# Two feed-forward stages joined into one pass, with the first products two chunks ahead

## The chip, the cores and the metric

The kernel runs on one core of one Trainium2 chip. TensorE multiplies matrices and writes to PSUM; VectorE, ScalarE and GpSimd (in the profile DVE, ACT and POOL) do the elementwise work; SP issues most of the transfers. The metric is the time of one execution in microseconds (us).

## What is computed

The whole reference is a chain of four layers on `x` of 2 x 2048 tokens with 512 features. The change touches the end of the third (a gated feed-forward part) and the fourth (an expert chosen per batch entry, with a layer norm behind it):

```python
x = x + (ctx @ Wo + bo)
h = _ln(x) * g2 + beta2
ff = _gelu2(h @ W1 + b1) @ W2 + b2        # _gelu2(x) = x * sigmoid(1.702 * x)
x = x + ff
...
Wi_b = Wi[expert_idx]                      # one expert of 8 for each batch entry
h = gelu(einsum('bsh,bhi->bsi', x, Wi_b) + bi_b, approximate=False)
o = einsum('bsi,bih->bsh', h, Wo_b) + bo_b
r = o + x
y = (r - mu) * rsqrt(var + 1e-12)
return y * g_b + be_b
```

Both hidden layers are 2048 wide. Everything is float32: each product is made of three matmuls in a reduced format, high x high, low x high and high x low, after each operand was split into a high part (a cast) and the low rest (a subtraction).

## The kernel before

The stages run one after the other (constants, embedding, projections, attention, `mix`, the gate's `feed`, the experts' `feed`), with `pass_done` between them: it clears the semaphores and holds all engines at a barrier. The last two stages are two calls of `feed(..., experts)`; names in the profile begin with `fd_` for the gate and `ex_` for the experts.

`feed` works on 8 groups of 512 tokens (`NG = 8`, `GT = 4` tiles of 128), four groups per batch entry (`GB = 4`). A group is 16 chunks of 128 hidden features (`FC = 16`). The order on every engine is written out by hand in its `body`:

- TensorE: `first(g, n, fc + 1)` (12 matmuls into one of two PSUM buffers `fp`), then `second(g, fc)` (12 matmuls into four accumulators `acc`). In the expert stage `turn` transposes one token tile of the next group after chunks 4 to 7. The first product of chunk 0 of the next group comes ahead of the last second product.
- ScalarE: `activate` (sigmoid or GELU) reads `fp`; `high` makes the high part of the next group's tokens; once per expert group it takes the square root for the layer norm, which changes its function table twice.
- VectorE: `split` (for the gate first the product with the sigmoid, L1623, then the cast L1626 and the subtraction L1628 that make the hidden values `hid`, two buffers of each), `low` for the tokens, and at the group's end `epilogue`: four sums of accumulator and residual (L1635), and for the experts statistics (L1644, L1646), reciprocal (L1649) and normalising (L1652) of all four tiles. All of `epilogue` lies between the split of chunk 0 and that of chunk 1 of the next group.
- GpSimd: `residual` adds the output bias to `res` (L1451), `finish` multiplies by gamma and adds beta, tile by tile (L1458, L1461), and `refill` loads and splits a new set of weights, in four quarters of each of the two matrices. A quarter of the first matrix may be overwritten when the last group's first products of its four chunks are done, one of the second when the second products are. The weights of batch entry 0's expert are filled in during the gate's last group, those of entry 1's during the fourth expert group.
- SP: per group the next tokens (L1399 or L1402), the next residual (L1437, when the sums have read `res`), and then the store of `o_t` (L1439), for which it waits until GpSimd or VectorE has finished it.

## Time and profile before

| | us |
|---|---|
| median of 3 runs | 4773.61 |
| lowest, highest | 4760.84, 4785.14 |
| the profiled execution | 4764.65 |
| its span (first to last instruction) | 4763.0 |
| TensorE busy in the span | 4263.3 (90%) |
| VectorE, GpSimd, ScalarE busy | 2777.4, 2642.4, 2202.2 |

The span is 1.65 us less than the execution's own time, and that execution is 9.0 us below the median. The busy shares are means over stages with different limits: attention ends at about 60% of the span, `mix` ends at about 3118 us, the gate stage runs from there to 3866, the expert stage to the end at 4763. "Granted clock" is the share of TensorE's full clock of 2.4 GHz that the chip allowed; the other level is 1.2 GHz.

### The profile page before, as it was taken

To read this page: it belongs to the slowest core of one execution; us is meant where nothing else is said; L and a number is where in the kernel's file an instruction comes from. 1 tells how busy PE (TensorE), PEld (TensorE's weight loads), DVE (VectorE), ACT (ScalarE), POOL (GpSimd) and SP (SyncE) were. 2 spreads that over 40 slices of the span, in tenths; PEclk is the share of its full clock that TensorE was granted. 3 is DMA by queue.
4 is the path that set the end of the run, shared out by engine and by line. 5 is a ranking of instruction groups with operands and counts; after the bars stand their busy time and mean duration, and the time that the engine had idled before them with its cause. 6 is when DMAs were issued, how large, how long until landed. Compare 5 with 4: busy or idle time off the path is not lost. (4 is left out here: it accounts for less than half of the span.)

```text
span 4763.0 us, 102492 instructions
## 1 busy us (share of the span) xinstructions
PE 4263.3 (90%) x36474; PEld 3354.3 (70%) x36474; DVE 2777.4 (58%) x5394; ACT 2202.2 (46%) x3132; POOL 2642.4 (55%) x999
## 2 busy tenths in 40 slices
PE   4687997989999999999999897789999958997997
PEld 1345875878788787878778786667777747776776
DVE  5454336878788787878778786634444423332333
ACT  4331115878788787878778785311111101111111
POOL 2042007989999998999989896710000151136112
PEclk9587998999999999999999998889999979998998
DMA  6345659898998989898998985711000130112000
GB/s 240 132 159 192 226 190 331 307 310 317 306 331 308 331 309 320 315 316 322 294 311 314 310 310 200 257 65 53 26 26 33 51 93 19 41 51 79 26 27 27
DMA packets 336644, 937.96 MB, mean 197 GB/s; under 512 B 43413, under 2 KB 141717, under 8 KB 266903
## 3 DMA queue, kind: packets, MB, share of 16 engines
q1 hardware_dynamic: 327030, 904.76, 55.1%
q0 software_dynamic: 9504, 31.99, 2.1%
q8 instruction: 39, 0.64, 0.1%
q14 instruction: 71, 0.57, 0.0%
HBM read 808.70 MB, written 127.93 MB: 197 GB/s over the span
## 5 line engine op out<-in xcount | busy, mean ns | idle before, releaser
L896 POOL TENSOR_TENSOR unit<-unit,mask 128x2048 f32<-128x2048 f32 x512 | 2084.6, 4151 | 411.0 <-DMA unit<-in_bias 355.4
L1045 DVE CUSTOM_DVE_ANT_0 unit<-score_ps,unit 128x1024 f32<-128x1024 f32 x1024 | 1213.1, 1222 | 458.3 <-PE score_ps L917 397.3
L988 ACT ACTIVATE unit<-unit,neg_max 128x2048 f32<-128x2048 f32 x512 | 1027.8, 2007 | 19.2 <-DVE neg_max L1052 19.2
L932 PE MATMUL turn_ps<-eye,unit 128*128 128x128 f32 x8192 | 1014.4, 278 | 1.2 <-ACT probs_t L995 0.9
L932 PEld LDWEIGHTS turn_ps<-eye,unit 128*128 128x128 f32 x8192 | 919.7, 143 | 108.7 <-issue 48.6
L995 ACT COPY probs_t<-turn_ps 128x512 f32<-128x512 f32 x1280 | 719.4, 584 | 341.2 <-PE turn_ps L932 341.2
L917 PE MATMUL score_ps<-k_stack,q_stack 128*128 128x512 f32 x2048 | 627.4, 428 | 115.6 <-DMA k_stack<-k_dram 96.8
L951 PE MATMUL out_ps<-probs_t,v_tile 128*32 128x128 f32 x16384 | 553.0, 276 | 0.4 <-ACT inv_t L1001 0.4
L917 PEld LDWEIGHTS score_ps<-k_stack,q_stack 128*128 128x128 f32 x2048 | 350.6, 191 | 272.0 <-issue 221.6
L1059 DVE COPY probs_t<-turn_ps 128x512 f32<-128x512 f32 x768 | 520.1, 684 | 13.0 <-PE turn_ps L932 12.6
L951 PEld LDWEIGHTS out_ps<-probs_t,v_tile 128*32 128x32 f32 x16384 | 416.5, 109 | 86.3 <-issue 86.3
L1529 PE MATMUL ex_acc<-w,ex_hid 128*128 128x512 f32 x1536 | 395.7, 408 | 40.0 <-DVE ex_hid L1628 40.0
L1517 PE MATMUL fd_fp<-fd_ht,w 128*128 128x512 f32 x1536 | 380.8, 397 | 16.9 <-DVE fd_ht L1610 14.1
L1517 PE MATMUL ex_fp<-ex_ht,w 128*128 128x512 f32 x1536 | 385.5, 400 | 4.2 <-PE ex_acc L1529 2.6
L1451 POOL TENSOR_TENSOR fd_res<-fd_res,fd_b_out 128x2048 f32<-128x2048 f32 x8 | 36.9, 4614 | 634.2 <-DMA fd_res<-x_dram 619.3
L1529 PE MATMUL fd_acc<-w,fd_hid 128*128 128x512 f32 x1536 | 380.1, 396 | 9.1 <-DVE fd_hid L1628 9.1
L1529 PEld LDWEIGHTS ex_acc<-w,ex_hid 128*128 128x128 f32 x1536 | 299.1, 195 | 115.8 <-DVE ex_hid L1628 33.7
L1574 ACT ACTIVATE fd_sig<-fd_fp,fd_gate_b 128x512 f32<-128x512 f32 x128 | 88.0, 688 | 618.8 <-PE fd_fp L1517 618.8
L1458 POOL TENSOR_TENSOR ex_o_t<-ex_o_t,ex_gamma 128x512 f32<-128x512 f32 x32 | 48.3, 1510 | 578.9 <-DVE ex_o_t L1652 578.9
L1517 PEld LDWEIGHTS fd_fp<-fd_ht,w 128*128 128x128 f32 x1536 | 289.1, 189 | 89.3 <-DVE fd_ht L1610 14.5
L1626 DVE CAST ex_hid<-ex_sig 128x512 fp32r<-128x512 f32 x128 | 83.2, 650 | 454.1 <-ACT ex_sig L1570 454.1
L1529 PEld LDWEIGHTS fd_acc<-w,fd_hid 128*128 128x128 f32 x1536 | 288.1, 188 | 81.7 <-DVE fd_hid L1628 10.6
(206 smaller groups left out, 3872.8 us busy)
## 6 DMA issues: line engine op xcount, KB each, us to landing
unit<-in_bias SPq DMA_DIRECT2D x512, 1024.0 KB, 7.1
mask<-mask_dram SPq DMA_DIRECT2D x128, 512.0 KB, 5.0
q_stack<-q_dram SPq DMA_DIRECT2D x512, 64.0 KB, 3.1
k_stack<-k_dram SPq DMA_DIRECT2D x128, 256.0 KB, 15.6
mask_dram<-mask_bf SPq DMA_DIRECT2D x32, 512.0 KB, 3.5
x2t<-x2t_dram SPq DMA_DIRECT2D x16, 1024.0 KB, 7.6
q_dram<-qk_parts SPq DMA_DIRECT2D x32, 512.0 KB, 2.8
k_dram<-qk_parts SPq DMA_DIRECT2D x32, 512.0 KB, 2.7
```

The source lines that it names most:

```text
L896: nc.gpsimd.tensor_tensor(unit[u][:], unit[u][:], mask[r % 2][:], ALU.add).then_inc(unit_masked, 1)
L917: last = mm(at, qst[t][:, h, :], kst[h][:, cols], start=True, stop=True)
L932: last = nc.tensor.transpose(at[:, kk * P:(kk + 1) * P], src[:, keys], keep.eye[:])
L951: last = mm(out_ps[h * DH:(h + 1) * DH, 0:P], vt[:, kt, h * DH:(h + 1) * DH], probs_t[t][:, h, kt, :], start=(kt == 0), stop=(kt == KT - 1))
L988: nc.scalar.activation(unit[u][:], unit[u][:], ACT.Exp, bias=neg_max[:, u:u + 1], accum_out=total[:, t, h:h + 1]).then_inc(exp_done, 1)
L995: nc.scalar.copy(probs_t[t][:, h, j * GRP:(j + 1) * GRP, :].rearrange("p k q -> p (k q)"), turn_ps[idx % T_BANKS][:]).then_inc(turn_free[i ...
L1045: nc.vector.tensor_tensor_reduce(out=unit[u][:, cols], in0=score_ps[half][:], in1=unit[u][:, cols], scale=1.0, scalar=LOWEST, op0=ALU.add, ...
L1059: nc.vector.tensor_copy(probs_t[t][:, h, j * GRP:(j + 1) * GRP, :].rearrange("p k q -> p (k q)"), turn_ps[idx % T_BANKS][:]).then_inc(turn ...
L1517: last = mm(fp[fc % 2][:], keep.w1[w][:, c, fc * P:(fc + 1) * P], ht[n][a][:, c, :], start=(m == 1), stop=(m == 3 * C))
L1529: last = mm(acc[t][:], hid[fc % 2][a][:, tok], keep.w2[w][:, fc, :], start=(fc == 0 and m == 0), stop=(fc == FC - 1 and m == 2))
L1574: nc.scalar.activation(sig[fc % 2][:], fp[fc % 2][:], ACT.Sigmoid, scale=1.702, bias=gate_b[:, fc:fc + 1]).then_inc(gate_ready, 1)
L1626: nc.vector.tensor_copy(hid[fc % 2][0][:], hid32[fc % 2][:]).then_inc(hid_high, 1)
```

## The change

`feeds` takes the place of both calls of `feed`. It runs over 16 groups, 0 to 7 with the gate's weights and 8 to 15 with the experts', with one set of semaphores, one set of buffers and no barrier between. The gate's last group already turns the first expert tokens and makes the experts' first products.

- TensorE makes `first` of chunk fc + 2 ahead of `second` of chunk fc, across group ends too; two first products stand at the very start.
- VectorE's `epilogue` keeps only the four sums, and writes them back into `res`. The statistics of two tiles each follow the splits of chunks 1 and 2 of the next group (`moments`), the root on ScalarE comes after the activation of chunk 3, and one tile each is normalised in chunks 4 to 7.
- `o_t` is gone. SP stores `res`, waits until the store has landed, and only then loads the next residual into it (`store`, `load_res`). In the experts' groups it stores the previous group inside the present one.
- The second refill is divided: the first quarter of both matrices, then `finish` and `residual` of the third and fourth expert group, then the other three quarters. After the fourth group gamma, beta and the output bias of the other expert are loaded by GpSimd into the same buffers.
- At the start all vectors are loaded at once: seven loads instead of two ahead of the first activation.
- The gate writes its product with the sigmoid over the sigmoid (`sig`) instead of into a buffer of its own.

```diff
-def feed(k, i, keep, scr, out, experts):
+def feeds(k, i, keep, scr, out):
...
-        res, o_t = sb("res", [P, GT, D]), sb("o_t", [P, GT, D])
...
+        res = sb("res", [P, GT, D])
...
+                def store(g, ex):
+
+                    if ex:
+                        sp.wait_ge(out_ready, (g - NG) * GT + GT)
+                    else:
+                        sp.wait_ge(acc_taken, g * GT + 2 * GT)
+                    sp.dma_start(tile_of(rows_out, g - NG) if ex else tile_of(scr.x4, g), res[:]).then_inc(out_stored, 16)
+                    sp.wait_ge(out_stored, g * 16 + 16)
...
+                def body(g, n, ex, more):
+                    if more is not None:
                         sp.wait_ge(hid_ready, g * FC + 1)
-                        load_h(sp, g + 1, 1 - n)
-                    sp.wait_ge(acc_taken, g * GT + 2 * GT)
-                    if more:
-                        sp.dma_start(res[:], tile_of(source, g + 1)).then_inc(res_loaded, 16)
-                    sp.wait_ge(out_ready, g * GT + GT)
-                    sp.dma_start(tile_of(dest, g), o_t[:]).then_inc(out_stored, 16)
-                over_pairs(sp, body)
-                sp.wait_ge(out_stored, 16 * NG + 16)
+                        if more:
+                            load_xs(g + 1, range(GT))
+                        else:
+                            load_h(g + 1)
+                    if ex and not (isinstance(g, int) and g == NG):
+                        store(g - 1, True)
+                        load_res(g, True)
...
-                if experts:
-                    with pool.Fori(0, GB - 1) as g:
-                        finish(g)
-                        residual(g + 1)
-                    refill(expert_weights(nc, pool, i, keep, 1), GB)
-                    finish(GB - 1)
-                    residual(GB)
-                    pool.wait_ge(out_ready, GB * GT)
-                    e = pool.value_load(keep.expert[0:1, 1:2], min_val=0, max_val=E - 1)
-                    for t, v in ((gamma, i.gamma), (beta, i.beta)):
-                        pool.dma_start(t[:], v[ds(e, 1)].to_broadcast([P, D])).then_inc(norm_loaded, 16)
-                    pool.wait_ge(norm_loaded, 32)
-                    with pool.Fori(GB, NG - 1) as g:
-                        finish(g)
-                        residual(g + 1)
-                    finish(NG - 1)
...
+                pool.wait_ge(vec_loaded, 16 * N_VEC)
+                residual(0, gate_out)
+                with pool.Fori(1, NG) as g:
+                    residual(g, gate_out)
+                refill(expert_weights(nc, pool, i, keep, 0), NG, range(QUARTERS))
+                residual(NG, expert_out)
+                with pool.Fori(NG, NG + GB - 2) as g:
+                    finish(g)
+                    residual(g + 1, expert_out)
+                second = expert_weights(nc, pool, i, keep, 1)
+                refill(second, NG + GB, range(1))
+                finish(NG + GB - 2)
+                residual(NG + GB - 1, expert_out)
+                refill(second, NG + GB, range(1, QUARTERS))
+                finish(NG + GB - 1)
+                pool.wait_ge(res_ready, NG + GB)
+                pool.wait_ge(out_ready, GB * GT)
+                e = pool.value_load(keep.expert[0:1, 1:2], min_val=0, max_val=E - 1)
+                for t, v in ((gamma, i.gamma), (beta, i.beta), (expert_out, i.be)):
+                    pool.dma_start(t[:], v[ds(e, 1)].to_broadcast([P, D])).then_inc(norm_loaded, 16)
+                pool.wait_ge(norm_loaded, 48)
+                residual(NG + GB, expert_out)
+                with pool.Fori(NG + GB, ALL - 1) as g:
+                    finish(g)
+                    residual(g + 1, expert_out)
+                finish(ALL - 1)
...
+                def body(g, n, ex, more):
+                    for fc in range(FC):
+                        if fc + 2 < FC:
+                            first(g, n, ex, fc + 2)
+                        elif more is not None:
+                            first(g + 1, 1 - n, more, fc + 2 - FC)
+                        second(g, ex, fc)
+                        if more and fc in TURN_AT:
+                            turn(g + 1, fc - TURN_AT[0])
+                for fc in range(2):
+                    first(0, 0, False, fc)
...
+                        if ex and fc == 2 and not (isinstance(g, int) and g == NG):
+                            deviations(g - 1)
+                    if more is None:
+                        deviations(g)
...
+                def moments(g, ts):
+                    link = Link(dve, own, base=2 * ts[0], per=2 * GT, at=g - NG)
+                    for t in ts:
+                        dve.wait_ge(acc_taken, g * GT + GT + t + 1)
+                        link(nc.vector.bn_stats(stats[:], res[:, t]))
+                        dve.sem_inc(idle_v, 1)
+                        link(nc.vector.bn_aggr(mv[:, t], stats[:]))
+                    if ts[-1] == GT - 1:
                         dve.sem_inc(var_ready, 1)
...
+                        if ex and not (isinstance(g, int) and g == NG):
+                            if fc < 2:
+                                moments(g - 1, (2 * fc, 2 * fc + 1))
+                            if fc == 4:
+                                invert(g - 1)
+                            if 4 <= fc < 4 + GT:
+                                normalise(g - 1, fc - 4)
...
```

On VectorE, at the end of an expert group inside the loop, before; `ex_acc` are the accumulators, the last row is the split of the next group's chunk 1:

```order
L1635 TENSOR_TENSOR ex_o_t<-ex_acc,ex_res 128x512 x4
L1644 BN_STATS ex_stats<-ex_o_t 128x6
L1646 BN_AGGR ex_mv<-ex_stats 128x2
L1644 BN_STATS ex_stats<-ex_o_t 128x6
L1646 BN_AGGR ex_mv<-ex_stats 128x2
L1644 BN_STATS ex_stats<-ex_o_t 128x6
L1646 BN_AGGR ex_mv<-ex_stats 128x2
L1644 BN_STATS ex_stats<-ex_o_t 128x6
L1646 BN_AGGR ex_mv<-ex_stats 128x2
L1649 RECIPROCAL ex_rstd<-ex_std 128x4
L1652 TENSOR_SCALAR ex_o_t<-ex_o_t,ex_mv,ex_rstd 128x512 x4
L1626 CAST ex_hid<-ex_sig 128x512
```

The same place in the changed kernel, where `ff_` stands for both stages:

```order
L1656 TENSOR_TENSOR ff_res<-ff_acc,ff_res 128x512 x4
L1648 CAST ff_hid<-ff_sig 128x512
L1650 TENSOR_TENSOR ff_hid<-ff_sig,ff_hid 128x512
L1662 BN_STATS ff_stats<-ff_res 128x6
L1664 BN_AGGR ff_mv<-ff_stats 128x2
L1662 BN_STATS ff_stats<-ff_res 128x6
L1664 BN_AGGR ff_mv<-ff_stats 128x2
L1648 CAST ff_hid<-ff_sig 128x512
L1650 TENSOR_TENSOR ff_hid<-ff_sig,ff_hid 128x512
L1662 BN_STATS ff_stats<-ff_res 128x6
L1664 BN_AGGR ff_mv<-ff_stats 128x2
L1662 BN_STATS ff_stats<-ff_res 128x6
```

The split of chunk 1 (CAST, TENSOR_TENSOR) has moved from behind the whole layer norm to right behind the four sums; the statistics stand between the splits of chunks 1, 2 and 3.

On TensorE, at the change from the gate to the experts, before; the barrier stands where the two branches are, the transposes of `ex_xs` are the experts' first tokens:

```order
L1529 MATMUL fd_acc<-w_0,fd_hid 128x512 x2
L1529 MATMUL fd_acc<-w_1,fd_hid 128x512
L1412 UNCONDITIONAL_BRANCH
L1493 UNCONDITIONAL_BRANCH
L1503 MATMUL ex_tp<-eye,ex_xs 128x128 x16
L1517 MATMUL ex_fp<-ex_ht,w_0 128x512 x2
L1517 MATMUL ex_fp<-ex_ht,w_1 128x512
```

In the changed kernel, in chunk 4 of the gate's last group:

```order
L1544 MATMUL ff_acc<-w_0,ff_hid 128x512 x2
L1544 MATMUL ff_acc<-w_1,ff_hid 128x512
L1516 REGISTER_ALU
L1517 REGISTER_ALU
L1519 MATMUL ff_tp<-eye,ff_xs 128x128 x4
L1527 REGISTER_ALU
L1532 MATMUL ff_fp<-ff_ht,w_0 128x512 x2
L1532 MATMUL ff_fp<-ff_ht,w_1 128x512
```

The transposes of the experts' first tile now stand between a second product of the gate and its next first product, and there is no branch of a barrier after the gate's last second product.

## Rows read from the trace of the kernel before

In the windows the columns are: stretch, its length, busy us (and instructions) of PE, PEld, DVE, ACT and POOL, granted clock, share of the DMA engines, GB/s.

**Rows 1.** windows of the gate and expert stages (columns in the sentence above)
```profile
3130.00:3865.00 735.00, 722.09 (x3072) 577.17 (x3072) 306.88 (x446) 103.51 (x157) 88.62 (x70) 1.00 0.11 38
3941.00:4741.00 800.00, 740.61 (x3151) 591.62 (x3150) 272.89 (x403) 124.56 (x176) 190.40 (x161) 0.96 0.12 38
```

**Rows 2.** groups on TensorE, 3120 to 4763: busy us, mean ns | idle, releaser
```profile
L1529 PE MATMUL ex_acc<-w,ex_hid 128*128 128x512 f32 x1536 | 395.7, 408 | 40.0 <-DVE ex_hid L1628 40.0
L1517 PE MATMUL ex_fp<-ex_ht,w 128*128 128x512 f32 x1536 | 385.5, 400 | 4.2 <-PE ex_acc L1529 2.6 <-DVE ex_ht L1613 1.4
...
L1529 PE MATMUL fd_acc<-w,fd_hid 128*128 128x512 f32 x1536 | 380.1, 396 | 9.1 <-DVE fd_hid L1628 9.1
```

**Rows 3.** timeline of TensorE, expert stage: start, us, what [idle before, releaser]
```profile
3955.68 2.96 PE L1529 MATMUL ex_acc<-w,ex_hid 128*128 128x512 f32 x12
...
3961.28 2.97 PE L1529 MATMUL ex_acc<-w,ex_hid 128*128 128x512 f32 x12
...
3967.32 2.96 PE L1529 MATMUL ex_acc<-w,ex_hid 128*128 128x512 f32 x12
```

**Rows 4.** timeline of TensorE at the stage change
```profile
3861.73 3.06 PE L1529 MATMUL fd_acc<-w,fd_hid 128*128 128x512 f32 x12 [1.04 <-DVE fd_hid L1628]
...
3936.74 5.13 PE L1529 MATMUL ex_acc<-w,ex_hid 128*128 128x512 f32 x12 [9.27 <-DVE ex_hid L1628]
...
3944.49 2.96 PE L1529 MATMUL ex_acc<-w,ex_hid 128*128 128x512 f32 x12
```

**Rows 5.** timeline of TensorE around the refill for batch entry 1
```profile
4355.35 2.96 PE L1529 MATMUL ex_acc<-w,ex_hid 128*128 128x512 f32 x12
4384.14 1.11 PE L1503 MATMUL ex_tp<-eye,ex_xs 128*128 128x128 f32 x4 [25.83 <-DMA ex_xs<-x_dram]
...
4389.39 2.97 PE L1529 MATMUL ex_acc<-w,ex_hid 128*128 128x512 f32 x12
```

**Rows 6.** timeline at the end of the first expert group
```profile
4026.90 2.47 DVE L1635 TENSOR_TENSOR ex_o_t<-ex_acc,ex_res 128x512 f32<-128x512 f32 x4
...
4034.39 3.87 DVE L1652 TENSOR_SCALAR ex_o_t<-ex_o_t,ex_mv,ex_rstd 128x512 f32<-128x512 f32 x4
...
4041.42 5.49 PE L1529 MATMUL ex_acc<-w,ex_hid 128*128 128x512 f32 x12 [4.92 <-DVE ex_hid L1628]
```

**Rows 7.** timeline at the start of the gate stage
```profile
3133.03 0.17 DVE L1667 TENSOR_SCALAR fd_gate_b<-fd_b_in 128x16 f32<-128x16 f32 x1 [2.28 <-DMA fd_b_out<-in_b]
...
3140.47 3.07 PE L1529 MATMUL fd_acc<-w,fd_hid 128*128 128x512 f32 x12 [1.55 <-DVE fd_hid L1628]
```

**Rows 8.** timeline of GpSimd, refill for batch entry 1 and after
```profile
4250.56 1.11 POOL L1118 DMA_DIRECT2D w_raw<-in_Wi  x2
...
4367.83 1.26 POOL L1458 TENSOR_TENSOR ex_o_t<-ex_o_t,ex_gamma 128x512 f32<-128x512 f32 x1
...
4378.46 4.49 POOL L1451 TENSOR_TENSOR ex_res<-ex_res,ex_b_out 128x2048 f32<-128x2048 f32 x1
```

**Rows 9.** transfers from 3120 to 4763: count, size, median us to landing
```profile
x_dram<-fd_o_t SPq DMA_DIRECT2D x8, 1024.0 KB, 8.8
...
ex_res<-x_dram SPq DMA_DIRECT2D x8, 1024.0 KB, 5.7
out<-ex_o_t SPq DMA_DIRECT2D x8, 1024.0 KB, 4.9
...
ex_beta<-in_beta POOLq DMA_DIRECT2D x1, 256.0 KB, 3.8
```

**Rows 10.** timeline of VectorE and GpSimd, quiet and beside a residual
```profile
3322.76 0.43 DVE L1626 CAST fd_hid<-fd_hid 128x512 fp32r<-128x512 f32 x1
...
3327.34 4.60 POOL L1451 TENSOR_TENSOR fd_res<-fd_res,fd_b_out 128x2048 f32<-128x2048 f32 x1 [83.82 <-DMA fd_res<-x_dram]
...
3328.34 3.89 DVE L1626 CAST fd_hid<-fd_hid 128x512 fp32r<-128x512 f32 x1
...
3332.27 0.69 DVE L1628 TENSOR_TENSOR fd_hid<-fd_hid 128x512 fp32r<-128x512 f32 x1
```

More of the change, by code:

```diff
@@ L1660, in body @@
[L1660 to L1669 removed]
+                            split(g, ex, fc + 1)
+                        elif more is not None:
+                            split(g + 1, more, 0)
@@ L1673 @@
+                body(ALL - 1, 1, True, None)
 class Names:
```

357 lines of the change are left out of this document (175 added, 182 removed).

## The prediction

> **What bounds the kernel now.** I read the table of windows first: which engine is full where. Over the gate stage's 735 us TensorE is busy 722 us at a granted clock of 1.00; over 800 us of the expert stage 741 us at 0.96 [rows 1]. So in both stages the matmuls are the bound, and the clock stays at its upper level (2.4 GHz) through more than 700 us of work without a break. What can be won is the time in which TensorE does not multiply, or multiplies slowly.
>
> The second view, the costliest groups on TensorE, names these gaps [rows 2]: second products of the experts waited 40.0 us for VectorE's split of the hidden values, second products of the gate 9.1 us; the busy time of the same 1536 matmuls is 395.7 us in the experts and 380.1 in the gate, because after a long idle time they run at the lower clock. The third view, the timeline of a steady stretch, gives the measure: the second products of two chunks start 5.60 us apart, and 6.04 us where four transposes lie between [rows 3]. A group of 512 tokens is 16 chunks, so about 16 x 5.60 + 0.4 = 90.0 us in the gate stage and 91.8 in the expert stage, where four chunks hold transposes (0.44 each). The 0.4 is the group's last wait of TensorE for itself (2.6 us over six, [rows 2]). Below, T is the start of a group's chunk 0.
>
> **What is removed.** Four places, each as measured time less the steady time of the same work.
> 1. The stage change. From the start of the gate's last second product (3861.73) to the start of the experts' second one (3944.49) are 82.8 us [rows 4]. The work in it is five blocks of 12 matmuls (2.80 each) and 16 transposes (4 x 0.44): 15.8. Excess 67.0 us. It holds the rest of the refill on GpSimd, the barrier, the loads of tokens and vectors, and a cold clock.
> 2. The refill for the second batch entry. 4355.35 to 4389.39 is 34.0 us where one chunk with a transpose takes 6.0 [rows 5]: excess 28.0. TensorE waited 25.83 us for a token tile, but its load stood on SP's queue behind the store of the last output, which waited for GpSimd to finish eight quarters of weights and then gamma and beta.
> 3. Seven group ends in the expert stage. VectorE runs its four sums, four pairs of statistics, waits for the root, and normalises (3.87 us for four tiles) before it splits chunk 1 [rows 6]. Idle: 40.0 less the 9.27 that belong to item 1 = 30.7. Slow matmuls after it (5.49 us for 12 that take 2.96): 395.7 - 380.1 = 15.6, less 2.2 of item 1 (5.13 - 2.97, [rows 4]) = 13.4. Together 44.1.
> 4. The gate's seven short waits: 9.1 less 1.55 at the start of the stage [rows 2, 7] = 7.5. One comes from GpSimd: beside its 4.60 us sum over 2048 elements, VectorE's cast takes 3.89 us [rows 10].
>
> Sum 67.0 + 28.0 + 44.1 + 7.5 = 146.6 us.
>
> **Does the change remove them all?** The order on TensorE becomes first(c+2), second(c). After first(c) ends, 8.4 us of other matmuls lie ahead of first(c+2), which needs the PSUM buffer of c, and 11.2 us ahead of second(c), which needs the split of c. The split may start when second(c-2) is done, 2.8 us in, so it has 8.4 us where it had under 4. Gate: sigmoid, product, cast and subtraction are four operations of under 0.8 us each (cast 0.43, subtraction 0.69, [rows 10]), and even with a GpSimd sum of 4.6 us in the way the window holds. So item 4 goes fully. At an expert group's end only the four sums (about 2.6 us, [rows 6]) stand between the split of chunk 0 and that of chunk 1; chunk 1's second product is due 8.4 us after the group's end. Item 3 goes fully; the statistics and the root (two table loads on ScalarE) lie in chunks 0 to 3, the normalising in 4 to 7, beside matmuls. What it costs when the cover is gone is rival 2.
>
> Stage change: the gate's last group now turns the experts' first tokens itself, and the weights are the question. One matrix quarter takes GpSimd (4367.83 - 4250.56) / 8 = 14.7 us [rows 8]. In the gate's last group GpSimd is first held by the residual, since `res` is now stored and only then loaded: sums done at about T+3, store 8.8, load about as much, sum 4.6 [rows 9, 10]: T+25. Eight quarters later it is T+143. TensorE wants the last quarter of the second matrix at chunk 12 of the next group, 90.0 + 67.2 + 1.8 + 2.8 = T+162, and the last of the first matrix at T+148, ready at T+128. So no stall; 0.4 us remain as for any group end. Item 1 is worth 66.6.
>
> Second refill: it starts in the fourth expert group at T+8.4 (first products of chunk 3), two quarters to T+38; the third group's gamma and beta wait for VectorE's last normalising (chunk 7, about T+49) and end at T+52; store 4.9 and load 5.7 [rows 9] and the 4.6 us sum give T+68; six quarters more T+156, which is T+64 of the fifth group (a group is 91.8). Needed there: first matrix at 57.8, ready at 49.5; second at 71.8, ready at 64. About 8 us of slack. Then gamma and beta of the fourth group (10.6 us for eight operations, [rows 8]) to T+75, store and load to T+86, the residual to T+91. The fifth group's sums want it at T+90, and the next group's second product wants the accumulators 2.8 us after the group's end, at T+94.6. So the chain fits by about 1 us. The new vectors (3.8 us, [rows 9]) are in by T+81. I charge 2 us here (bounds 0 and 20, see rival 1).
>
> **What is added.** At the start ScalarE and GpSimd now wait for seven vector loads where there were two. The landing of the last of the two let VectorE go at 3133.03, and the first second product came at 3140.47 [rows 7]. Five more loads, two reads of the expert's number and a broadcast follow it on SP, so that landing comes 3 to 8 us later; sigmoid then starts about 3 us later than now. Against it stands that first(0,1) and first(0,2) are done ahead. I take +2 us (bounds -1 and +8). The end of the kernel (sums, statistics, root, normalise, gamma and beta, store) keeps its order: 0. SP's order per expert group (token loads, store, residual load) waits for nothing that TensorE needs within 40 us: 0. Otherwise the instructions are the same.
>
> Net 146.6 - 0.4 - 2 - 2 = 142.2 us. The span is 4763.0 and this execution's own time 4764.65; the change gives 4622.5 by that. The median of the runs shown is 4773.61, 9.0 above this execution; 4773.6 - 142.2 = **4631 us**.
>
> **A rule weighed.** Beside GpSimd's residual, VectorE's cast of 0.43 us takes 3.89 [rows 10]. The Trainium skill, "SBUF — State Buffer", section "Who interferes with whom", says that the port pair of the two engines is an exclusive lock, held for the whole instruction, by VectorE for two-port copies and for operations with two SBUF inputs. The trace agrees: 3.89 us is the rest of a 4.60 us sum. By that rule normalising and splitting in one chunk queue behind several GpSimd operations; what this would give is rival 2.
>
> **Rivals.**
> 1. GpSimd's chain around the second refill is late (14%). For it: 1 us and 8 us of slack against 14.7 us per quarter measured while VectorE ran, and now VectorE also normalises beside it. Against: six quarters would have to take 16 us each. At 18 us the chain is 20 us late, and TensorE stands for about as long at the fifth expert group's end: 4651. I give it 4640 to 4662.
> 2. The pieces of layer norm take the split's time in chunks 4 to 7 (7%). VectorE's work in such a chunk is cast 0.43, subtraction 0.69 [rows 10], the tokens' low part, a subtraction of the same size, 0.69, and normalising 3.87 / 4 = 0.97 [rows 6] = 2.8 us; with each of three or four held by one 1.26 us operation of GpSimd [rows 8] that is 6.6 us or more against 6.04. Over four chunks that is 2 us, less than the 7 us in hand, so it only decides from 2 us per chunk on. At 1 us of stall in each of 32 chunks: 4663.
> 3. The change does not do what it says at the group ends (5%): if the split of chunk 1 is late whatever its place in the order, for instance by the sums, item 3's 44 us stay: 4675.
> 4. Slower than before (4%): the single `res` buffer. Before, output and residual had a buffer each, and a load could pass a store. Now finish, store, load and sum follow each other in every expert group, ready at T+68 of 89. If store and load took 5 times as long (53 us), the residual would come at T+110, each of 7 groups would stand 21 us, plus the slow clock after it 2 us: 161 us, and 4792. It decides from 142 / 7 - 2 = 18 us of standing per group on; transfers of 4.9 to 8.8 us speak against it.
>
> **Chances.** Forecast 70% (4608 to 4645), rivals 14, 7, 5 and 4%. The low end takes the lower bounds of the two charges (-5), the scatter of the runs before (the lowest is 12.8 us under the median) and first products that ran slowly after a gap and that I did not count (385.5 us of busy time against 380.1 for as many second products of the gate, [rows 2], so 5); the high end takes in rival 1 and the lower half of rival 2: 4662. That leaves about 16% out. A measurement of this kernel tells about 0.5% (24 us) from no change; faster by more holds in the forecast and rivals 1 to 3: 95%, within 2%, slower 3%.
>
> **What would show it.** In the profile after: no gap on TensorE between the last gate matmul and the first expert one; second products 5.6 or 6.0 us apart across group ends; busy time of the experts' second products near 380 us instead of 395.7; granted clock 1.00 over both stages. Right in size if the span is about 4621 us. Wrong if second products still wait for the split at group ends (rival 3) or in chunks 4 to 7 (rival 2), if TensorE waits for weights or the accumulators in or after the fifth expert group (rival 1), or if VectorE's sums wait for GpSimd's residual in every group (rival 4).

## The result, and the profile after

| | before | changed |
|---|---|---|
| median of four runs each (us) | 4775.74 | 4631.96 |
| lowest and highest | 4760.84 to 4785.14 | 4602.91 to 4658.80 |
| profiled execution: own time, span | 4764.65, 4763.0 | 4637.98, 4636.3 |
| feed time of that execution | 1632.2 | 1487.3 |

The ratio of the times is 0.970, with a 95% interval of 0.967 to 0.973. Predicted were 4631 us, with 4608 to 4662 around it.

The last row is the measure for everything below. **Feed time** is the span less the start of the first feed matmul (3130.80 before, 3148.98 after). The change touches almost nothing ahead of that matmul, yet this part took 18.2 us longer in the second profile; whole times of single executions of the changed kernel lie 56 us apart. That scatter lies ahead of the feed stages for the most part: the first feed matmul starts between 3109.93 and 3153.27 in the profiled executions below, and the feed time of the changed kernel repeats within 0.8 us (last experiment). So the 126.7 us between the two profiled times understates the change; the feed time fell by 144.9. It leaves out the wait of TensorE just ahead of its first feed matmul, which was 14.1 us in the profile before and 15.5 to 17.4 in every other one below, also in those whose gate stage starts as before. Each step below rests on one profile of each kernel, and only the changed kernel was profiled twice.

The groups on TensorE, 3100 to 4640, of the kernel after (busy us, mean ns | idle us before, by what ended it), answer to [rows 2]:

```profile
L1532 PE MATMUL ff_fp<-ff_ht,w 128*128 128x512 f32 x3072 | 764.7, 397 | 26.3 <-DVE ff_ht L1639 16.9 <-PE ff_acc L1544 5.8 <-DVE ff_sig L1645 3.3
L1544 PE MATMUL ff_acc<-w,ff_hid 128*128 128x512 f32 x3072 | 758.5, 396 | 0.0
L1519 PE MATMUL ff_tp<-eye,ff_xs 128*128 128x128 f32 x128 | 19.2, 272 | 0.0
```

No second product waits for anything any more, where 49.1 us stood before. What first products still wait for is the start of the stage (16.9 and 3.3) and TensorE's own end of each group (5.8). Busy time of all second products is 758.5, where 395.7 + 380.1 = 775.8 stood. The windows of the two halves, with the columns of [rows 1]:

```profile
3164.00:3884.00 720.00, 717.22 (x3076) 575.09 (x3076) 306.06 (x446) 105.71 (x161) 84.71 (x69) 1.00 0.11 39
3885.00:4613.00 728.00, 725.14 (x3160) 582.27 (x3160) 273.61 (x405) 121.81 (x176) 227.46 (x197) 1.00 0.15 50
```

TensorE is busy 99.6% of both, at its upper level (granted clock 1.00). The stage change, timeline of TensorE, answers to [rows 4]:

```profile
3881.49 2.96 PE L1544 MATMUL ff_acc<-w,ff_hid 128*128 128x512 f32 x12
3884.87 3.05 PE L1532 MATMUL ff_fp<-ff_ht,w 128*128 128x512 f32 x12 [0.41 <-PE ff_acc L1544]
3887.76 2.96 PE L1544 MATMUL ff_acc<-w,ff_hid 128*128 128x512 f32 x12
```

From the start of the gate's last second product to that of the experts' first one are 6.27 us, two blocks of 12 matmuls (5.60) and 0.67. Of the 67.0 us of excess nothing is left but the wait of any group's end. The tightest place is the end of the fifth expert group, on all engines:

```profile
4326.63 0.41 SPq L1416 DMA_DIRECT2D out<-ff_res  x1
...
4331.17 0.39 SPq L1399 DMA_DIRECT2D ff_res<-x_dram  x1
...
4339.69 4.60 POOL L1463 TENSOR_TENSOR ff_res<-ff_res,ff_expert_out 128x2048 f32<-128x2048 f32 x1 [10.28 <-DMA ff_res<-x_dram]
4339.85 5.00 DVE L1650 TENSOR_TENSOR ff_hid<-ff_sig,ff_hid 128x512 fp32r<-128x512 f32 x1
...
4344.77 2.47 DVE L1656 TENSOR_TENSOR ff_res<-ff_acc,ff_res 128x512 f32<-128x512 f32 x4
...
4345.24 3.06 PE L1532 MATMUL ff_fp<-ff_ht,w 128*128 128x512 f32 x12 [0.29 <-PE ff_acc L1544]
```

The group's chunk 0 began at 4253.34; the residual ends at 4344.3, T+91 as worked out. The first sum is done at 4345.5, and the next group's second product wants the first accumulator at 4348.1: TensorE does not notice. In room for the residual (a sum before that product takes 0.69) it is about 3 us.

At the start of the stage:

```profile
3148.98 7.38 PE L1532 MATMUL ff_fp<-ff_ht,w 128*128 128x512 f32 x24 [16.92 <-DVE ff_ht L1639]
...
3157.93 0.17 DVE L1700 TENSOR_SCALAR ff_gate_b<-ff_gate_in 128x16 f32<-128x16 f32 x1 [9.01 <-DMA ff_expert_in<-in_bi]
...
3159.67 4.36 PE L1532 MATMUL ff_fp<-ff_ht,w 128*128 128x512 f32 x12 [3.32 <-DVE ff_sig L1645]
...
3163.92 3.06 PE L1544 MATMUL ff_acc<-w,ff_hid 128*128 128x512 f32 x12
```

VectorE stands 9.01 us for the last expert vector. The first second product comes 14.9 us after the first feed matmul, where it was 9.7; one more block of first products (2.8) is done by then, so the start lost 2.5 us (1.8 in the second profile of this kernel, where the distance is 14.3).

### The profile page after: what moved, and what is told of

Its sections match the earlier page's. It is cut to its first block and busy times, and to the rows that moved or that the text cites. A ratio compares the mean times of both kernels' runs of the same rounds, so it can differ in the third digit from the quotient of the medians.

```text
span 4636.3 us, 102094 instructions
## 1 busy us (share of the span) xinstructions
PE 4245.8 (92%) x36474; PEld 3347.5 (72%) x36474; DVE 2772.4 (60%) x5394; ACT 2199.3 (47%) x3131; POOL 2648.4 (57%) x1000
## 5 line engine op out<-in xcount | busy, mean ns | idle before, releaser
L1532 PE MATMUL ff_fp<-ff_ht,w 128*128 128x512 f32 x3072 | 764.7, 397 | 26.3 <-DVE ff_ht L1639 16.9
L1544 PE MATMUL ff_acc<-w,ff_hid 128*128 128x512 f32 x3072 | 758.5, 396 | 0.0
L1532 PEld LDWEIGHTS ff_fp<-ff_ht,w 128*128 128x128 f32 x3072 | 574.5, 188 | 170.1 <-DVE ff_ht L1639 17.2
L1544 PEld LDWEIGHTS ff_acc<-w,ff_hid 128*128 128x128 f32 x3072 | 576.9, 188 | 140.4 <-issue 0.3
L1648 DVE CAST ff_hid<-ff_sig 128x512 fp32r<-128x512 f32 x256 | 166.2, 649 | 487.7 <-PE ff_acc L1544 487.1
L1585 ACT ACTIVATE ff_sig<-ff_fp,ff_gate_b 128x512 f32<-128x512 f32 x128 | 88.2, 690 | 589.2 <-PE ff_fp L1532 586.0
L1582 ACT ACTIVATE ff_sig<-ff_fp,ff_expert_in 128x512 f32<-128x512 f32 x128 | 88.3, 690 | 425.1 <-PE ff_fp L1532 423.2
L1470 POOL TENSOR_TENSOR ff_res<-ff_res,ff_gamma 128x512 f32<-128x512 f32 x32 | 42.4, 1326 | 345.6 <-DVE ff_res L1674 345.6
L1645 DVE SCALAR_TENSOR_TENSOR ff_sig<-ff_fp,ff_gate_in,ff_sig 128x512 f32<-128x512 f32 x128 | 96.0, 750 | 222.7 <-ACT ff_sig L1585 222.7
L1650 DVE TENSOR_TENSOR ff_hid<-ff_sig,ff_hid 128x512 fp32r<-128x512 f32 x256 | 207.7, 812 | 8.8
```

Source lines behind the costliest of these rows:

```text
L1532: last = mm(fp[fc % 2][:], keep.w1[w][:, c, fc * P:(fc + 1) * P], ht[n][a][:, c, :], start=(m == 1), stop=(m == 3 * C))
L1544: last = mm(acc[t][:], hid[fc % 2][a][:, tok], keep.w2[w][:, fc, :], start=(fc == 0 and m == 0), stop=(fc == FC - 1 and m == 2))
L1648: nc.vector.tensor_copy(hid[fc % 2][0][:], sig[fc % 2][:]).then_inc(hid_high, 1)
L1650: nc.vector.tensor_tensor(hid[fc % 2][1][:], sig[fc % 2][:], hid[fc % 2][0][:].bitcast(F32), ALU.subtract).then_inc(hid_low, 1)
```

## The experiments

The changes are undone from one side and added from the other. From the kernel before: the store's place, the pieces and two chunks ahead are put in, alone or on top of one another. From the changed kernel: one property taken away, or one delay put in. Feed times of the profiled executions (us):

| kernel | feed time | step |
|---|---|---|
| before | 1632.2 | |
| before, two chunks ahead | 1607.8 | -24.4 |
| before, store behind token loads | 1604.2 | -28.0 |
| the same, layer norm in pieces and refill divided too | 1566.2 | -38.0 from 1604.2 |
| the same, two chunks ahead too | 1544.2 | -22.0 from 1566.2 |
| changed (single pass too) | 1487.3 | -56.9 from 1544.2 |
| changed, one chunk ahead | 1497.4 | +10.1 |
| changed, whole layer norm at group end | 1511.9 | +24.6 |
| changed, waits for the whole refill | 1531.1 | +43.8 |
| changed, refill undivided | 1544.6 | +57.3 |

### One chunk ahead

```diff
-                        if fc + 2 < FC:
-                            first(g, n, ex, fc + 2)
+                        if fc + 1 < FC:
+                            first(g, n, ex, fc + 1)
...
-                for fc in range(2):
-                    first(0, 0, False, fc)
+                first(0, 0, False, 0)
```

> The changed kernel with TensorE one chunk ahead again (first products of chunk c+1 before second products of chunk c), everything else as changed. Judged in the trace by the feed time, from the first feed matmul to the end of the span: 1487.3 us in the changed kernel, 1632.2 before. Theory: what emptied the expert group ends is that layer norm left them, and two chunks ahead pays only for the gate's short waits (7.5 us) and 2.8 us at the start: about 1498 us (1495 to 1502), no second product of the experts waiting over 1 us at a group end. Rival: two chunks ahead carries the group ends and the chunks with normalising, since a split then has 8.4 us instead of under 4: the group ends or chunks 4 to 7 wait again, 1 us in 32 chunks or more: 1525 us or above.

Measured: 1497.4 us, in the theory's range. TensorE's groups, 3120 to 4720, of this kernel:

```profile
L1544 PE MATMUL ff_acc<-w,ff_hid 128*128 128x512 f32 x3072 | 760.7, 397 | 11.6 <-DVE ff_hid L1649 9.9 <-DVE ff_res L1655 1.6
```

Of the 9.9 us 6.5 are the wait of the stage's first second product, and four waits of 0.84 to 0.92 lie inside expert groups. No group end waits for a split. The 1.6 is new: the refill waits for the first products of chunk 3, which now come a chunk later (it starts 14.9 us into the fourth group, in the changed kernel 9.3), and that uses up the room of the fifth group's residual. With the pieces and the single pass in place, two chunks ahead is worth 10 us of 145.

### Whole layer norm at the group's end

```diff
-                        if ex and fc == 2 and not (isinstance(g, int) and g == NG):
-                            deviations(g - 1)
-                    if more is None:
+                    if ex:
                         deviations(g)
...
                     epilogue(g)
-                    if more is None:
+                    if ex:
                         moments(g, range(GT))
                         invert(g)
```

and the pieces in the body's loop are gone.

> The changed kernel with the layer norm of a group whole again at the group's end (all statistics, root, normalising behind the four sums), two chunks ahead and everything else as changed. Feed time 1487.3 us in the changed kernel. Theory: the block (four sums 2.7, statistics 4.3, root with its table load about 2, normalising 3.9) holds the activation and split of chunk 1 to about 13 us after the group's end, and they are due 5.6 and 8.4 us after it also with two chunks ahead; each of seven ends costs 5 to 6 us of idle TensorE and 2 us of slow matmuls: +45 us (35 to 55), 1532. Rival: two chunks ahead hides the block: under +10, 1497 or less.

Measured: 1511.9 us, +24.6, outside both; the ratio to before is 0.978 (0.974 to 0.981), where the change has 0.970. One group's end, all engines:

```profile
4059.66 1.28 ACT L1589 ACT_TABLE_LOAD   x1
...
4067.91 3.06 PE L1532 MATMUL ff_fp<-ff_ht,w 128*128 128x512 f32 x12 [0.69 <-PE ff_acc L1544]
...
4072.13 0.30 ACT L1589 ACTIVATE ff_std<-ff_mv,ff_eps 128x4 f32<-128x4 f32 x1 [11.18 <-DVEq L1664]
...
4072.67 3.87 DVE L1672 TENSOR_SCALAR ff_res<-ff_res,ff_mv,ff_rstd 128x512 f32<-128x512 f32 x4
...
4074.60 3.07 PE L1532 MATMUL ff_fp<-ff_ht,w 128*128 128x512 f32 x12 [0.83 <-ACT ff_sig L1582]
...
4079.73 3.06 PE L1544 MATMUL ff_acc<-w,ff_hid 128*128 128x512 f32 x12 [2.07 <-DVE ff_hid L1648]
```

The mechanism is the theory's (the activation and the split of chunk 1 are late), its size about half: 2.9 us of idle at this end, and the 12 matmuls behind take 3.06, not the 5.49 of [rows 6] (at one of the seven ends they took 4.59). Two things were mis-sized. The table for the root was loaded 12 us before the root, during ScalarE's wait, and costs nothing (the load back for the Gelu, 1.28 us at 4072.56, still lies in the way); and the sums start 2.7 us before TensorE's group end, not at it. Two chunks ahead so hides about half of the block's 44.1 us, and the pieces are worth 25 us here.

### Separate stages, two chunks ahead

The same edit of `body` as above, the other way round, in the kernel before.

> The kernel before, two stages and a barrier, with nothing changed but TensorE two chunks ahead in both stages. Feed time 1632.2 us before. Theory: the gate's short waits go (7.5 us) and up to 2.8 us at each stage's start, the expert group ends stay as they are (44 us): 1620 to 1626. Rival: two chunks ahead hides most of the group ends: 1590 or less.

Measured: 1607.8 us, between theory and rival. Waits of TensorE in this kernel (waiting line, awaited, us in total, times, longest):

```profile
PE ex_tp L1503 <- DMA ex_xs<-x_dram: 84.7, 4, 49.0
PE ex_fp L1517 <- ACT ex_sig L1571: 14.0, 8, 4.5
PE ex_acc L1529 <- DVE ex_hid L1629: 12.9, 6, 2.2
```

A group end still costs about 1.4 + 2.2 us of idle, a little more than in the experiment before, but the slow matmuls behind it are gone at all ends but one. The theory had the group ends untouched, and there it was wrong. And the token wait at the second refill is 33.35 us here, where it was 25.83: TensorE only arrives sooner at a load that stands behind a late store.

### Separate stages, the store behind the token loads

In `body` on SP (the gate stores as before; the last expert group's store comes behind the loop):

```diff
                         load_h(sp, g + 1, 1 - n)
+                    if experts and not (isinstance(g, int) and g == 0):
+                        store(g - 1)
                     sp.wait_ge(acc_taken, g * GT + 2 * GT)
                     if more:
                         sp.dma_start(res[:], tile_of(source, g + 1)).then_inc(res_loaded, 16)
+                    if not experts:
+                        store(g)
+
+                def store(g):
                     sp.wait_ge(out_ready, g * GT + GT)
                     sp.dma_start(tile_of(dest, g), o_t[:]).then_inc(out_stored, 16)
...
```

> The kernel before with one thing changed: in the expert stage SP stores a group's output after the next group's token loads have been issued, not ahead of them; layer norm, refill and look-ahead stay as before. Feed time (first feed matmul to the end of the span) 1632.2 us before. Theory: the 25.8 us for which TensorE waited for a token tile at the second refill were that store in SP's queue; they go with their excess of 28.0: 1604 (1600 to 1608), and no weight is late, since the refill ends about 34 us into the fifth group. Rival: behind the token load the weights are late too, or the store comes due later and stops the fifth group's sums: at most 10 us go, 1622 or more.

Measured: 1604.2 us, ratio 0.995 (0.992 to 0.998). The token waits of the whole kernel are those of the stage change:

```profile
PE ex_tp L1514 <- DMA ex_xs<-x_dram: 51.1, 3, 48.5
```

So item 2 of the prediction is one line's place in a queue (28.0 us for 28.0, where feed times of one kernel repeated within 0.8), with the refill still in one piece.

### Separate stages, pieces; pieces and two ahead

`moments`, `invert`, `normalise` and `deviations` as in the changed kernel, the store moved as above, and on GpSimd:

```diff
+                    second = expert_weights(nc, pool, i, keep, 1)
+                    refill(second, GB, range(1))
+                    finish(GB - 2)
+                    residual(GB - 1)
+                    refill(second, GB, range(1, QUARTERS))
```

> The kernel before, two stages and a barrier, one chunk ahead, with the layer norm of the experts in pieces among the next group's chunks; the order that this needs comes with it (SP stores a group's output after the next group's token loads, GpSimd refills one quarter of each matrix before the third group's gamma and beta and the rest after), output and residual keep a buffer each. Feed time 1632.2 us before. Theory: the group ends (44.1 us) go, and with the store behind the token loads the 28 us at the second refill too: 1560 (1555 to 1568). Rival A: the 28 us were the weights and not the store: 1588. Rival B: with one chunk ahead the pieces make chunks 4 to 7 wait, 1 us in 28 chunks: 1588 too, but with short waits of second products for the split in chunks 4 to 7.

> The kernel before, two stages and a barrier, with layer norm in pieces (with the order of store and refill that it needs) and TensorE two chunks ahead. Only the single pass is missing from the changed kernel. The pieces alone gave a feed time of 1566.2 us. Theory: the remaining waits for the split (5.4 in the gate, 8.5 in the experts) and some 3 us at the starts go: about 1550, and the stage change keeps its 67 us, which is the whole distance to the changed kernel: 1487.3 + 67 = 1554; range 1546 to 1556. Rival: more than the stage change is missing (the second refill is not mended without the single pass): 1570 or more.

Measured: 1566.2 us, in the range, and 1544.2, 1.8 us under it; the second has a ratio of 0.985 (0.981 to 0.989). The distance left to the changed kernel is 56.9 us and not the 67 of the theory. The 38.0 us of the first hold the divided refill too, which no run separates from the pieces. In the first, TensorE's waits:

```profile
PE ex_acc L1544 <- DVE ex_hid L1648: 16.7, 7, 8.2
...
PE fd_acc L1544 <- DVE fd_hid L1648: 7.0, 8, 1.6
```

8.2 is the stage's start. The rest are four waits of 1.67 us and two shorter ones inside the groups, which the kernel before did not have: the pieces move the residual to a place where it catches a split, as it does in the gate:

```profile
4089.99 4.76 POOL L1462 TENSOR_TENSOR ex_res<-ex_res,ex_b_out 128x2048 f32<-128x2048 f32 x1
...
4090.35 4.95 DVE L1648 TENSOR_TENSOR ex_hid<-ex_sig,ex_hid 128x512 fp32r<-128x512 f32 x1
```

With two chunks ahead both groups of waits are gone. What is left between the second kernel and the changed one is the stage change, here from its timeline of TensorE:

```profile
3824.86 8.58 PE L1544 MATMUL fd_acc<-w,fd_hid 128*128 128x512 f32 x36
3881.94 1.97 PE L1518 MATMUL ex_tp<-eye,ex_xs 128*128 128x128 f32 x8 [48.51 <-DMA ex_xs<-x_dram]
...
3902.72 4.59 PE L1532 MATMUL ex_fp<-ex_ht,w 128*128 128x512 f32 x12 [4.36 <-ACT ex_sig L1586]
3907.15 2.96 PE L1544 MATMUL ex_acc<-w,ex_hid 128*128 128x512 f32 x12
```

From 3824.86 to 3907.15 are 82.3 us, with 18.6 of work (six blocks of 2.80 and 16 transposes): an excess of 63.7. In the kernel with the pieces alone it was 67.6 by the same count.

### Waiting for the refill at the stage change

```diff
+                    if more and not ex:
+                        pe.wait_ge(keep.w_ready[0], 2 * QUARTERS * PARTS)
+                        pe.wait_ge(keep.w_ready[1], 2 * QUARTERS * PARTS)
```

> The changed kernel, but TensorE waits at the end of the gate's last group until all of the first expert's weights are in; tokens, vectors and first products of two chunks are done by then as changed. Feed time 1487.3 us in the changed kernel, where the refill ends at 3929.4 and the last gate product at 3884.9. Theory: at the stage change the refill's rest was the larger part of the 67 us and barrier, loads and their turning the smaller: TensorE stands 44.5 us and is slow for some 2.5 after it: 1534 (1530 to 1540), which leaves 20 of 67 for barrier and loads. Rival: the barrier and the loads were the bulk; then the refill, with TensorE at rest, ends much sooner than at 3929 and this costs under 25 us: below 1512.

Measured: 1531.1 us, +43.8, in the range; the ratio to before is 0.980 (0.976 to 0.985).

```profile
3899.82 5.48 PE L1532 MATMUL ff_fp<-ff_ht,w 128*128 128x512 f32 x12 [42.70 <-POOL w L1131]
```

The refill's rest is so the larger part of the stage change: 42.7 us of idle and some 2.5 of slow matmuls behind it, about 45 of the 63.7 us of excess above. It now runs beside the next group's first chunks. The other 18 or so are barrier, loads and turning; that is a difference, as no run takes the barrier away alone. The step of 56.9 is smaller than 63.7 because the single pass also loses 4.0 us at the start (14.9 for 11.0) and some 2 in the groups.

### The refill undivided

```diff
-                refill(second, NG + GB, range(1))
+                refill(second, NG + GB, range(QUARTERS))
                 finish(NG + GB - 2)
                 residual(NG + GB - 1, expert_out)
-                refill(second, NG + GB, range(1, QUARTERS))
```

> The changed kernel with the second expert's refill in one piece: all eight quarters ahead of gamma and beta of the third expert group, instead of two ahead and six behind. Feed time 1487.3 us in the changed kernel. Theory (with one buffer for output and residual a late gamma and beta makes the next sums late): refill from 9 us into the fourth group, 8 x 14.5 us, then gamma and beta 11, store 5, load 6, sum 4.6: the residual is ready 61 us after the fourth group's end, where 2 us are free: TensorE stands 58 us and is slow for 2: 1547 (1540 to 1555). Rival: dividing the refill changes nothing that TensorE feels, as the output has until the next group's end: under 1495.

Measured: 1544.6 us, +57.3, ratio 0.980 (0.975 to 0.985).

```profile
4283.51 1.26 POOL L1470 TENSOR_TENSOR ff_res<-ff_res,ff_gamma 128x512 f32<-128x512 f32 x1
...
4304.35 4.49 POOL L1463 TENSOR_TENSOR ff_res<-ff_res,ff_expert_out 128x2048 f32<-128x2048 f32 x1 [10.17 <-DMA ff_res<-x_dram]
...
4309.62 4.98 PE L1543 MATMUL ff_acc<-w,ff_hid 128*128 128x512 f32 x12 [55.96 <-DVE ff_res L1655]
```

The theory holds, in place (the fourth group's end) and size. But it is not the one buffer alone: with the pieces, the third group's gamma and beta fall into the fourth group, and on GpSimd the residual stands behind them and both behind the refill. Of the way to the residual, the buffer's part is the 10.2 us for which GpSimd waits for store and load. How much of the 57 us would stay with two buffers no run shows; dividing the refill takes all of it away.

### Room in the chain behind the second refill

Ahead of `finish(NG + GB - 1)`, three times:

```diff
+                    nc.gpsimd.tensor_tensor(h32[:], h32[:], gate_out[:].unsqueeze(1).to_broadcast([P, GT, D]), ALU.add).then_inc(delayed, 1)
+                    pool.wait_ge(delayed, n + 1)
```

> The changed kernel with three more GpSimd additions of 4.55 us over unused data between the end of the second refill and gamma and beta of the fourth expert group: 13.7 us more in the one chain that the prediction called short of room. Feed time (first feed matmul to the end of the span) 1487.3 us in the changed kernel. Theory: in its trace that chain's residual ends 3.0 us before TensorE would wait for the fifth group's sums, so of 13.7 us 10.7 show, with some 2 us of slow matmuls: 1499 (1497 to 1502). Rival: the chain has more room than the trace shows, as the engines ahead of it only wait for one another: under 1492.

Measured: 1501.0 us.

```profile
4345.49 4.98 PE L1548 MATMUL ff_acc<-w,ff_hid 128*128 128x512 f32 x12 [11.63 <-DVE ff_res L1660]
```

13.7 us of delay gave 11.6 of idle and, with the slow matmuls behind, 13.7 of feed time. So the room was 2 to 3 us, and the chain has no other.

### Room for the output in every group

The same two lines, seven times, in `finish` ahead of the last tile of five groups.

> The changed kernel with seven more GpSimd additions of 4.55 us over unused data inside gamma and beta of five expert groups (all but the two around the second refill and the last), so that output, store, load and residual of these come 32 us later through the one buffer. Feed time 1487.3 us in the changed kernel. Theory: the residual ends 66.7 us into a group and TensorE would wait from 94.0 us on, which leaves 27.3 us free: of 31.9 us 4.6 show at each of five group ends, with up to 2 us of slow matmuls each: 1487.3 + 23 to 33 = 1510 to 1520. Rival 1 (the one buffer was closer to its end than read, or GpSimd's additions hold up VectorE's splits through the group): 1540 or above. Rival 2 (the buffer does not matter at all): under 1492.

Measured: 1548.6 us, +61.3: rival 1 by the number, but not by the buffer. All engines in the first delayed group:

```profile
4009.43 29.14 POOL L1471 TENSOR_TENSOR ff_h<-ff_h,ff_gate_out 128x2048 f32<-128x2048 f32 x6 [2.94 <-DVE ff_res L1680]
...
4014.63 4.84 DVE L1654 CAST ff_hid<-ff_sig 128x512 fp32r<-128x512 f32 x1
...
4019.51 4.93 DVE L1656 TENSOR_TENSOR ff_hid<-ff_sig,ff_hid 128x512 fp32r<-128x512 f32 x1
4024.36 4.81 DVE L1654 CAST ff_hid<-ff_sig 128x512 fp32r<-128x512 f32 x1
...
4024.49 4.46 PE L1550 MATMUL ff_acc<-w,ff_hid 128*128 128x512 f32 x12 [2.93 <-DVE ff_hid L1656]
```

Beside back-to-back additions on GpSimd, each operation of the split takes as long as one of them, 4.8 to 5.0 us instead of 0.43 and 0.69. A chunk's two then take 9.7 us, where TensorE needs 5.6. Waits of this kernel, TensorE and then VectorE:

```profile
PE ff_acc L1550 <- DVE ff_hid L1656: 37.8, 14, 3.9
```

```profile
DVE ff_res L1662 <- POOL ff_res L1464: 5.2, 1, 5.2
```

TensorE waits 14 times for the split and never for the sums; the sums themselves waited once for the residual. The granted clock over 4012 to 4042 was 0.89, and the matmuls behind ten of the 14 gaps took 4.2 to 4.6. So the probe disturbed what it was to measure. An output that comes 7 x 4.86 = 34 us later did not stop TensorE through the buffer, but the delayed groups were 12 us longer themselves; how much later it may come beyond this stays open.

### A start and an end of their own

The gate vectors count on a semaphore of their own (`gate_loaded`), which VectorE and GpSimd wait for at the start; the rest is waited for before GpSimd's second residual and the first Gelu. At the end, in place of the normalising pass and GpSimd's `finish(ALL - 1)`:

```diff
+                        for t in range(GT):
+                            nc.vector.scalar_tensor_tensor(res[:, t], res[:, t], mv[:, t, 0:1], gamma[:], ALU.subtract, ALU.mult).then_inc(turned, 1)
                         invert(g)
                         for t in range(GT):
+                            dve.wait_ge(turned, t + 1)
+                            nc.vector.scalar_tensor_tensor(res[:, t], res[:, t], rstd[:, t:t + 1], beta[:], ALU.mult, ALU.add).then_inc(out_ready, 1)
```

> The changed kernel with two edits. Start: the two gate vectors get a semaphore of their own, so that the first sigmoid, split and residual no longer wait for the five expert vectors issued behind them. End: the last group's gamma and beta go to VectorE, as (x - mean) * gamma ahead of the root and (that) * 1/deviation + beta after it, instead of a normalising pass and eight operations of GpSimd. Feed time 1487.3 us in the changed kernel. Theory: the first second product starts 12 us after the first feed matmul instead of 14.9 (3 us); at the end the store is issued about 6 us sooner: 1478 (1475 to 1481). Rival: the start gives nothing, since GpSimd's residual then lies beside the first casts and holds them: 1481.

> The changed kernel again, unaltered, for the spread of the feed time between two profiled executions and as a measure for the run before it. Theory: the feed time repeats within 2 us of 1487.3 although the whole time of single executions differs by up to 56 us, since the spread lies ahead of the feed stages. Rival: the feed time spreads like the whole time, by 5 us or more.

Measured, median of six executions each: this version 4610.58 us (0.966 of before, 0.963 to 0.969), the changed kernel again 4621.64 (0.969, 0.966 to 0.972). The intervals overlap; the feed times do not leave it open: 1475.6 against 1486.5, and 1487.3 the first time. The repeat is the evidence for the measure: the same kernel differs by 0.8 us in feed time. For the kernel before there is no such repeat. The start and the end of this version:

```profile
3153.27 11.15 PE L1533 MATMUL ff_fp<-ff_ht,w 128*128 128x512 f32 x36 [15.47 <-DVE ff_ht L1641]
...
3164.25 2.96 PE L1545 MATMUL ff_acc<-w,ff_hid 128*128 128x512 f32 x12
...
4618.53 2.74 DVE L1697 SCALAR_TENSOR_TENSOR ff_res<-ff_res,ff_mv,ff_gamma 128x512 f32<-128x512 f32 x4 [0.15 <-DVE ff_mv L1666]
...
4621.40 2.74 DVE L1701 SCALAR_TENSOR_TENSOR ff_res<-ff_res,ff_rstd,ff_beta 128x512 f32<-128x512 f32 x4
4624.16 0.38 SPq L1417 DMA_DIRECT2D out<-ff_res  x1
```

The first second product comes 11.0 us after the first feed matmul instead of 14.9 (14.3 in the repeat), the first three blocks of first products run without a gap, and the store is issued 12.7 us after the sums start instead of 19.2. That is 3.3 to 3.9 and 6.6 of the 10.9 to 11.7; the 1475.6 lies in the theory's range.

## Why the prediction was right, and where it was not

The forecast's places and mechanism held: TensorE has no wait left in the stages but its own, and the feed time fell by 144.9 us where 142.2 net were worked out. The items of the prediction are places, so they are first compared by place. Each stretch between two second products is taken less 2.80 us for a block of 12 matmuls and 0.44 for four transposes, in both profiles:

| place | worked out | measured |
|---|---|---|
| start | -2 | -2.5 |
| gate stage (item 4) | 7.5 | 8.2 |
| stage change (item 1) | 66.6 | 66.3 |
| expert stage: refill and group ends (items 2 and 3) | 72.1, less 2 for the chain | 72.8 |

No term is off by more than 2 us, and the largest miss is the charge for the chain, which cost nothing. What the experiments add is which part of the change wins each item, and here the parts overlap:

- **Item 2, refill for batch entry 1, 28.0:** 28.0 with the store's place alone. The cause given (the token load behind the store in SP's queue) is shown.
- **Items 3 and 4, group ends and the gate's short waits.** Neither part does its item alone. The pieces (with the divided refill) brought 38.0 of the 44.1, because they moved a GpSimd residual into the way of a split, which the prediction did not speak of. Two chunks ahead on top brought 22.0 and not 7.5: 5.4 of waits in the gate, 8.5 in the experts, 4.9 at the two stage starts (1.0 and 3.9, where a block of first products now fills part of the wait), and 3.2 spread over the groups. Two chunks ahead is worth 24.4 us without pieces and store, 22.0 with them and 10.1 in the single pass.
- **"At an expert group's end only the four sums stand between":** right, and the normalising in chunks 4 to 7 cost nothing that shows. With the block back at the end, it costs 24.6.
- **Item 1, stage change:** about 45 us are the refill's rest. As the last step it is worth 56.9, since two chunks ahead has taken 3.9 before and the step holds the start's loss. "So no stall" at the refill: none.
- **Start, +2 charged:** +2.5 against before. Against the separate kernels with two chunks ahead, whose first second product came 10.9 and 11.0 us after their first feed matmul, the five more vectors cost 3.3 to 4.0.
- **GpSimd's chain, +2 charged:** 0. "The chain fits by about 1 us": by 2 to 3; T+68 and T+91 for the two residuals were T+67 and T+91.
- **Level:** that the forecast lies 1 us from the median is in part luck. The medians carry the scatter ahead of the feeds: a second set of runs gives 4770.24 - 4621.64 = 148.6 where the first gives 143.8, and the feed time fell by 2.7 us more than worked out.

The rivals. **1**, late chain: no stall, but 2 to 3 us from it, and the delay shows its shape (11.6 us for 13.7). **2**, layer-norm pieces in the split's time: the lock is real, its cost hidden. VectorE's groups from 3885 to 4610, of the kernel after:

```profile
L1650 DVE TENSOR_TENSOR ff_hid<-ff_sig,ff_hid 128x512 fp32r<-128x512 f32 x127 | 114.8, 904 | 4.4
L1648 DVE CAST ff_hid<-ff_sig 128x512 fp32r<-128x512 f32 x127 | 82.7, 651 | 331.4 <-PE ff_acc L1544 331.4
...
L1674 DVE TENSOR_SCALAR ff_res<-ff_res,ff_mv,ff_rstd 128x512 f32<-128x512 f32 x28 | 17.0, 608 | 0.3
```

Cast and subtraction take 651 and 904 ns on average against 0.43 and 0.69 alone, and VectorE still waits 331 us for TensorE. The seven-fold addition shows a case in which the rival decides: GpSimd works without a pause over several chunks. (The rival's price counts 32 chunks; seven groups have 28.) The rule quoted in the prediction (the Trainium skill, "SBUF — State Buffer", "Who interferes with whom") has the port pair held for a whole instruction. The trace agrees: 4.8 to 5.0 us for either operation of the split is one whole addition of GpSimd. **3**, the pieces do nothing: no; 38.0 and 24.6 us by two ways. **4**, the one buffer: not at 34 us more in five groups (longer ones). With the refill undivided the residual is late at one place, for 57 us, the buffer's store and load being 10 of the way.

## What to carry to other kernels

Measure each part in both orders before it is credited: here "two chunks ahead" is worth 10, 22 or 24 us, by what is in place already. When a transfer is late, look first at what its queue has ahead of it: one store's place was 28 us. When stages that share the buffers of their weights are joined, the larger part of the gain can be that the refill's rest runs under the next stage (here about 45 of 64 us), and what then needs care is the chain of the engine that refills: work out its time to the end and put its other duties between the pieces of the refill.

## What was not expected of the hardware

- A gap of TensorE cost about the same behind it whether it was 5 or 56 us long: the 12 matmuls behind 4.92, 11.63, 42.70 and 55.96 us of idle took 5.49, 4.98, 5.48 and 4.98 us, against 2.96. In the windows of the undivided refill the granted clock is back at 1.00 within 6 us:

```profile
4309.00:4315.00 6.00, 5.38 (x15) 4.30 (x16) 5.32 (x11) 0.00 (x0) 0.00 (x0) 0.59 0.00 0
4315.00:4321.00 6.00, 6.00 (x28) 4.82 (x27) 3.17 (x8) 2.27 (x3) 0.00 (x0) 1.00 0.00 0
```

- Gaps of 0.8 and 2.1 us five microseconds apart cost only themselves (3.07 and 3.06 us behind them, granted clock 1.00), and at six of the seven group ends of that kernel no slow matmuls followed. At the seventh, after a gap of 2.19 us, the 12 took 4.59. Gaps of 1.9 to 3.9 us beside the seven-fold addition mostly had slow matmuls behind them (ten of 14 with 4.2 to 4.6 us). What tells the two apart was not tried.
- An operation of VectorE's split can be held to eleven times its own length by GpSimd additions in a row, without either engine showing a wait: it stands in the duration of the operation (a cast of 4.84 us for 0.43), not in its idle time.
